# Feed-forward of a fused layer: unit weights multiplied on GpSimd, rows normalised on ScalarE, routing in two parts, loads reordered

### What does this kernel compute?

```
gate = xf @ Wg + bg                                # 8 experts, the best 6 kept
w    = softmax over the kept, columns 0..5 that are kept
g, u = xf @ Wgate + bgate, xf @ Wup + bup          # 6 routed units, 256 -> 128
eo   = (silu(g) * u) @ Wdown + bdown
routed_out = sum over units of eo * w
share = silu(xf @ Ws_up + bs_up) @ Ws_down + bs_down   # 2 shared units
x = layernorm(x + routed_out + share)
```

### What was edited?

GpSimd instead of VectorE multiplies each routed unit by its weight, so `hidden` has four buffers, and the low part of a unit follows the multiplication of the next. VectorE's routing is cut into two parts, behind units 4 and 5. Layer norm's subtraction and multiplication of `z`, two passes on GpSimd, become four ScalarE activations with scale and shift. Low rows come after the last unit's gate on VectorE, and TensorE waits for them only before the last two matmuls of unit 0. SP stores the last attention batch's rows behind the load of `y_tok` for batch 2 and the weights of batch 1.

```diff
@@ -41,7 +41,7 @@
 BLOCKS = 4
-ROUTE_STEPS, ROUTE_EXP = 17, 4
+ROUTE_STEPS, ROUTE_EXP, ROUTE_HALF = 17, 4, 10
 SLOTS = 32
@@ -137,7 +137,7 @@
         y_tok, y_res = x_t[:].rearrange("p c s -> p (c s)").rearrange("p (t d) -> p t d", t=TT), x_b
-        y_blk = view(0, DC * SEQ).rearrange("p (j d q) -> p j d q", j=4, d=DC)
+        y_blk = view(12288, DC * SEQ).rearrange("p (j d q) -> p j d q", j=4, d=DC)
         b_rows = q_lo[:, 0].rearrange("p a m -> p (a m)").rearrange("p (t n) -> p t n", t=TT)
@@ -145,7 +145,7 @@
         tanh_pre = view(11264, 2 * SEQ).rearrange("p (m q) -> p m q", m=2)
-        hidden = view(12288, 2 * SEQ).rearrange("p (m q) -> p m q", m=2)
+        hidden = view(0, 4 * SEQ).rearrange("p (m q) -> p m q", m=4)
         w_g = sb("w_g", [P, DC, SLOTS])
@@ -233,7 +233,7 @@
         gated = sems("gated", 2)
-        h_set = sems("h_set", 2)
+        shared_set, h_set = sems("shared_set", SHARED), sems("h_set", 2)
         h_hi_set = sems("h_hi_set", 2)
@@ -413,8 +413,6 @@
             sp.dma_start(y_res[:].rearrange("p t d -> p (t d)"), x1_dram[0]).then_inc(y_res_loaded, 16)
-            x1_out(last, BATCH + 1)
-            sp.wait_ge(x1_stored, 16 * BATCH + 16)
@@ -431,7 +429,7 @@
             def weights_ahead(b):
-                nb, made = sp.snap(b + 1), [sp.snap(b * (UNITS // 2) + k + 2) for k in range(2)]
+                nb, made = sp.snap(b + 1), [sp.snap(b * (ROUTED // 2) + k + 1) for k in range(2)]
                 weights_out(nb)
@@ -439,7 +437,7 @@
             def last_weights_in(b):
-                used = sp.snap(sp.snap(b - 1) * (UNITS // 2) + UNITS // 2)
+                used = sp.snap(sp.snap(b - 1) * (ROUTED // 2) + ROUTED // 2)
                 for s in h_set:
@@ -455,6 +453,8 @@
             weights_ahead(0)
+            x1_out(last, BATCH + 1)
+            sp.wait_ge(x1_stored, 16 * BATCH + 16)
             with sp.Fori(1, BATCH - 2) as b:
@@ -690,7 +690,15 @@
-            def product(dst, w, unit):
+            def product(dst, w, unit, late=None):
+                if late is not None:
+                    for d in range(DC):
+                        pe.matmul(dst, w[:, 0, d, unit], y_hi[:, d], start=(d == 0), stop=False)
+                        pe.matmul(dst, w[:, 1, d, unit], y_hi[:, d], start=False, stop=False)
+                    pe.wait_ge(y_lo_set, late)
+                    for d in range(DC):
+                        mm = pe.matmul(dst, w[:, 0, d, unit], y_lo[:, d], start=False, stop=(d == DC - 1))
+                    return mm
                 for d in range(DC):
@@ -722,7 +730,6 @@
                 pe.wait_ge(y_hi_set, b1)
-                pe.wait_ge(y_lo_set, b1)
                 for u in range(UNITS):
@@ -730,7 +737,7 @@
                     if u < SHARED:
-                        product(bank[u % 2][:], w_sh_v, u).then_inc(pre[u % 2], 1)
+                        product(bank[u % 2][:], w_sh_v, u, b1 if u == 0 else None).then_inc(pre[u % 2], 1)
                     else:
@@ -839,8 +846,8 @@
-            def normalise_rows(M):
-                act.wait_ge(shift_set, M.b1)
+            def normalise_rows(made):
+                act.wait_ge(shift_set, made)
                 for q in range(TT):
@@ -876,7 +883,7 @@
                         if M is not None and M.pair == PAIRS - 1:
-                            normalise_rows(M)
+                            normalise_rows(M.b1)
                     if Q is None:
@@ -951,11 +958,14 @@
                 def split_hi(u):
-                    act.wait_ge(h_set[u % 2], at[u // 2 + 1])
+                    if u < SHARED:
+                        act.wait_ge(shared_set[u], b1)
+                    else:
+                        act.wait_ge(h_set[u % 2], at_e[u // 2])
...
                         act.wait_ge(down, act.snap(b * UNITS + (u - 2 if u >= 3 else (-1, 0, -2)[u])))
-                    act.copy(h_hi[:, SLOT[u]], hidden[:, u % 2]).then_inc(h_hi_set[u % 2], 1)
+                    act.copy(h_hi[:, SLOT[u]], hidden[:, u % 4]).then_inc(h_hi_set[u % 2], 1)
@@ -989,8 +999,12 @@
                         weights_high()
-                    if u == (3 if first else 5) and more:
+                    if u == 5 and more:
                         odds_of(act.snap(b + 1))
+                    if u == 4 and not first:
+                        normalise_rows(act.snap(b + BATCH))
+                    if u == 7 and first:
+                        normalise_rows(BATCH)
                 split_hi(UNITS - 1)
@@ -1005,6 +1019,7 @@
             ff_batch(BATCH - 1, False, False)
+            normalise_rows(2 * BATCH)
@@ -1109,8 +1124,8 @@
-            def shifts(M):
-                dve.wait_ge(rstd_set, dve.snap(2 * M.b + 2))
+            def shifts(n):
+                dve.wait_ge(rstd_set, dve.snap(2 * n + 2))
                 dve.scalar_tensor_tensor(out=shift[:], in0=mv[:, :, 0], scalar=-1.0, in1=rstd[:], op0=ALU.mult,
@@ -1139,7 +1154,7 @@
                         if M is not None and M.pair == PAIRS - 1:
-                            shifts(M)
+                            shifts(M.b)
                     else:
@@ -1199,53 +1214,56 @@
-            def route(b, src):
+            def route(b, src, part):
...
+                if part == 0:
+                    dve.wait_ge(routed, dve.snap(b + 1))
...
+                    assert steps[0] == ROUTE_HALF
+                else:
+                    dve.wait_ge(odds_set, dve.snap(b + 1))
...
+                    assert steps[0] == ROUTE_STEPS
...
@@ -1258,7 +1276,8 @@
             scaled(items[6])
-            route(0, bank[4])
+            route(0, bank[4], 0)
+            route(0, bank[4], 1)
@@ -1299,42 +1318,41 @@
                     dve.wait_ge(tanh_set[u % 2], at[u // 2 + 1])
-                    if u >= 2:
-                        dve.wait_ge(h_hi_set[u % 2], at[u // 2])
-                    dve.wait_ge(h_lo_set[u % 2], at[u // 2 + 1])
-                    op = dve.scalar_tensor_tensor(out=hidden[:, u % 2], in0=tanh_pre[:, u % 2], scalar=1.0,
+                    if u >= 2 or not first:
+                        dve.wait_ge(h_lo_set[u % 2], at[u // 2])
+                    op = dve.scalar_tensor_tensor(out=hidden[:, u % 4], in0=tanh_pre[:, u % 2], scalar=1.0,
                                                   in1=half_pre[:, u % 2], op0=ALU.add, op1=ALU.mult)
                     if u < SHARED:
-                        op.then_inc(h_set[u % 2], 1)
-                        if u == 1:
-                            if not first:
-                                down_rows(dve.snap(b - 1))
+                        op.then_inc(shared_set[u], 1)
+                        if u == 1 and not first:
+                            down_rows(dve.snap(b - 1))
                         continue
                     op.then_inc(silu_set[u % 2], 1)
-                    if u == UNITS - 1 and more:
-                        low_rows(dve.snap(b + 1))
                     dve.wait_ge(silu_set[u % 2], at_e[u // 2])
-                    dve.scalar_tensor_tensor(out=hidden[:, u % 2], in0=bank[2 + u % 2][:], scalar=b_up[:, u:u + 1],
-                                             in1=hidden[:, u % 2], op0=ALU.add, op1=ALU.mult).then_inc(gated[u % 2], 1)
+                    dve.scalar_tensor_tensor(out=hidden[:, u % 4], in0=bank[2 + u % 2][:], scalar=b_up[:, u:u + 1],
+                                             in1=hidden[:, u % 4], op0=ALU.add, op1=ALU.mult).then_inc(gated[u % 2], 1)
                     if first and u == 2:
...
                         residual(items[7])
-                        route(dve.snap(b + 1), bank[5])
-                    dve.wait_ge(gated[u % 2], at_e[u // 2])
-                    e = u - SHARED
-                    dve.wait_ge(w_loaded[e // 2], dve.snap(32 * b + 32))
-                    dve.tensor_tensor(hidden[:, u % 2], w_b[e // 2][:, e % 2], hidden[:, u % 2], ALU.mult)\
-                       .then_inc(h_set[u % 2], 1)
-                    if u == 4 and more and not first:
-                        route(dve.snap(b + 1), bank[5])
-                    if u == 6 and ahead:
-                        rows_cut(2 if first else dve.snap(b + 2))
+                        route(1, bank[5], 0)
+                    if first and u == 4:
+                        route(1, bank[5], 1)
+                        some_stats(items[7], 0)
                     if first and u == 5:
-                        some_stats(items[7], 0)
                         some_stats(items[7], 2)
...
                         all_means(items[7])
+                    if first and u == 7:
+                        shifts(BATCH - 1)
+                    if u == 3 and not first:
+                        shifts(dve.snap(b + BATCH - 1))
+                    if u in (4, 4 + 1) and more and not first:
+                        route(dve.snap(b + 1), bank[5], u - 4)
+                    if u == 6 and ahead:
+                        rows_cut(2 if first else dve.snap(b + 2))
+                    if u == UNITS - 1 and more:
```

(101 more changed lines are left out.)

### What did one profiled run look like?

One profiled execution on the slowest core, in us unless ns is written; L12 is line 12 of the kernel. 1 busy time (PEld: TensorE's weight loads), 2 busy tenths in 40 slices (PEclk: granted clock), 3 DMA queues, 4 the chain that ended last, 5 costly groups with the idle time before them and its releaser, 6 DMA issues.

```text
span 1262.4 us, 18898 instructions
## 1 busy us (share of the span) xinstructions
PE 1142.1 (90%) x5552; PEld 772.3 (61%) x5552; DVE 1036.5 (82%) x1425; ACT 688.6 (55%) x1593; POOL 676.2 (54%) x503
## 2 busy tenths in 40 slices
PE   6799999999999999999999999999766988889985
PEld 4555565565565655555565565565346877778774
DVE  4698989899899988989998998999546678687774
ACT  3466566566665755666665666667432444334442
POOL 2356565665665665656665666666524443444434
PEclk9999999999999999999999999999888899899898
DMA  9278787788878878887887887888841434534420
GB/s 326 63 184 194 174 197 180 189 200 201 206 183 198 199 182 192 202 204 175 207 198 183 200 193 192 200 187 203 213 124 54 78 99 111 107 86 105 107 69 33
DMA packets 143423, 208.25 MB, mean 165 GB/s; under 512 B 32800, under 2 KB 102176, under 8 KB 142880
## 3 DMA queue, kind: packets, MB, share of 16 engines
q1 hardware_dynamic: 141104, 201.90, 66.5%
q10 hardware_dynamic: 2288, 5.99, 1.7%
HBM read 56.28 MB, written 9.96 MB: 52 GB/s over the span
## 4 chain that ended last, share of the span: by engine, by line
PE 40%; SPq 24%; DVE 14%; issue 9%; DMA 7%; POOL 3%; ACT 2%; POOLq 0%; DVEq 0%; ACTq 0%
SPq L339 21%; PE u_bank L541 9%; DMA arena<-arena 5%; DVE arena L1076 5%; PE s_bank L695 4%; PE s_bank L696 3%; PE s_bank L697 3%; PE s_bank L579 3%; PE q_bank L511 3%; PE s_bank L581 3%; PE s_bank L580 3%; DVE neg_max L1129 2%; PE z_bank L713 2%; PE z_bank L715 1%; PE z_bank L714 1%
## 5 line engine op out<-in xcount | busy, mean ns | idle before, releaser
L872 ACT ACTIVATE arena<-s_bank,neg_max 128x512 f32<-128x512 f32 x512 | 347.8, 685 | 199.1 <-DVE neg_max L1129 193.7
L1129 DVE TENSOR_REDUCE neg_max<-s_bank 128x2 f32<-128x1024 f32 x256 | 307.0, 1199 | 49.7 <-PE s_bank L581 48.4
L1076 DVE STREAM_TRANSPOSE arena<-arena 128x1024 f32<-128x1024 f32 x256 | 315.6, 1233 | 5.5 <-DMA arena<-arena 4.9
L1389 POOL TENSOR_TENSOR q_lo<-roped,q_hi 128x512 fp32r<-128x512 f32 x128 | 167.7, 1310 | 202.2 <-ACT q_hi L815 202.2
L541 PE MATMUL u_bank<-arena,v_lat 128*64 128x512 f32 x1024 | 251.9, 614 | 26.3 <-DMA arena<-arena 26.2
L579 PE MATMUL s_bank<-k_split,q_hi 128*128 128x512 f32 x512 | 214.7, 419 | 9.2 <-issue 3.9
L581 PE MATMUL s_bank<-k_split,q_lo 128*128 128x512 f32 x512 | 201.3, 393 | 0.0
L580 PE MATMUL s_bank<-k_split,q_hi 128*128 128x512 f32 x512 | 200.6, 392 | 0.0
L1448 POOL TENSOR_TENSOR u_lo<-arena,u_hi 128x512 fp32r<-128x512 f32 x64 | 89.1, 1392 | 184.2 <-ACT u_hi L958 184.1
L541 PEld LDWEIGHTS u_bank<-arena,v_lat 128*64 128x64 f32 x1024 | 63.1, 137 | 149.6 <-issue 112.7
L579 PEld LDWEIGHTS s_bank<-k_split,q_hi 128*128 128x128 f32 x512 | 96.0, 188 | 78.9 <-POOL q_lo L1389 37.2
(11 more groups left out here) (146 smaller groups left out, 2100.9 us busy)
## 6 DMA issues: line engine op xcount, KB each, us to landing
arena<-arena SPq DMA_DIRECT2D x1024, 128.0 KB, 2.4
inv_b<-inv_scratch SPq DMA_DIRECT2D x128, 128.0 KB, 3.6
arena<-w_scratch SPq DMA_DIRECT2D x48, 256.0 KB, 9.8
x_t<-in_xT SPq DMA_DIRECT2D x8, 512.0 KB, 5.7
x_b<-in_x SPq DMA_DIRECT2D x8, 512.0 KB, 6.2
k_split<-k_split ACTq DMA_DIRECT2D x16, 256.0 KB, 4.9
x_scratch<-z SPq DMA_DIRECT2D x8, 512.0 KB, 4.1
x_t<-x_scratch SPq DMA_DIRECT2D x8, 512.0 KB, 14.1
```

What stands on the lines that cost most here:

```text
L872: e = act.activation(probs[:, k % 2, m * SEQ:(m + 1) * SEQ], s_bank[k % 2][:, m], ACT.Exp, bias=neg_max[:, S.buf, j:j + 1], accum_out=sums ...
L1076: dve.transpose(rows[:, k // 2, 8 * (k % 2):8 * (k % 2) + 8], probs[:, k % 2].rearrange("p (a g c) -> p a g c", a=8, g=4)).then_inc(turned ...
L1129: dve.tensor_reduce(neg_max[:, S.buf, 2 * k:2 * k + 2], s_bank[k % 2][:], AX.X, ALU.max, negate=True).then_inc(rowmax[k], 1)
L1389: pool.tensor_tensor(q_lo[:, Q.buf, h], roped[:, h], q_hi[:, Q.buf, h].bitcast(F32), ALU.subtract)\
```

### How long did it take before?

| what | value |
|---|---|
| median of 3 runs | 1261.48 us (1260.39 to 1264.99) |
| the profiled execution | 1264.56 us, span 1262.4 us |
| busy share PE / DVE / ACT / POOL | 90% / 82% / 55% / 54% |
| mean granted clock of TensorE, 1020 to 1220 us | 0.91 to 0.97 per stretch of 40 us |
| PE busy in 40 us, 1020 to 1180 | 35.4 |
| PE busy in 940 to 980 | 26.9, clock 0.85 |
| first silu of batch 1, 3 and 7 on VectorE | at 983.82, 1061.12 and 1215.74 us: 38.65 us a batch |

### What was expected?

TensorE was taken to set the feed-forward's pace, with transfers started from the low rows bounding next. Gains of 20 us in batches, 7 in batch 0 and 2 at the end made 29 of 1261.5: 1233 us predicted, range 1219 to 1249.

### Faster or slower?

Faster: a run takes 0.76% less time than it did.

| | before | after |
|---|---|---|
| median | 1262.58 us (1260.39 to 1265.33, 5 runs) | 1252.4 us (1251.63 to 1255.69, 5 runs) |
| ratio to before | | 0.9924, 95% interval 0.9901 to 0.9948 |
| span of the profiled execution | 1262.4 us | 1250.4 us |

What follows compares the result with a forecast made beforehand.

Steps and rivals of the forecast that it cites:

- The two stops of TensorE, 3.0 us at the low rows and 1.6 us at a gate: Feed-forward, every batch: TensorE stands still before the first product and before a product of unit 7, together 4.6 of 38.65 us.
- VectorE should end its low rows 2.5 to 3 us earlier: Feed-forward batch: with six multiplications of 1.0 us gone and half the router behind unit 5, low rows end 2.5 to 3 us earlier.
- 2.9 us a batch, seven times, 20 us: Feed-forward: of 4.6 us of TensorE stops a batch, 2.9 come back, seven times; unit 5's low part and router transfers keep the rest.
- Batch 0, net 7 us: Batch 0: TensorE's 11.0 us stop goes as rows load first, but batch 1 waits some 4 us for the store; net 7 us.
- The end, 2 us: Very end of the kernel: one of the two GpSimd passes of 2.2 us goes, gaining 2 us.
- The sign: Whole kernel: faster by over 0.5% at chance 0.93, within 0.5% at 0.04, slower at 0.03.
- the way to the other side: Each batch: GpSimd's longer chain makes units' last products over 4 us late, time about 1268 us; slower had chance 0.03.

### Why the gain was a third of the forecast

**The main cause.** VectorE's chain of dependent work, which closes the loop of a batch, did not get shorter: 21.0 us before, 21.0 to 21.6 after, where the forecast took 2.5 to 3 us off it. A batch of the feed-forward is a loop: VectorE's low rows of batch b, the regrouping of batch b+1's rows and TensorE's products up to its router matmuls, and from there VectorE's chain of units, router, cut and low rows. The first stretch took a mean of 17.8 us before (16.2 to 18.8, the shortest at a granted clock of 1.00) and 16.9 after; here lie 4.4 of the 5.8 us won in batches 2 to 6. The second took 21.0 us before in each batch that cut rows, and 21.0 to 21.6 in all but one of those after. The six multiplications did leave VectorE, 3.4 us of them inside the chain, but three things filled their place: the last unit's gate, 0.75 us, now stands ahead of the low rows; the second router part, moved behind unit 5, grew from 1.5 to 3.1 us beside GpSimd's passes; and the rows to be cut were loaded up to 3.0 us too late, as their load stands in the queue behind the regrouping and the weights. TensorE, meanwhile, got a new stop of up to 3.2 us for unit 5's low part. With the multiplication put back on VectorE and the rest of the change kept, the kernel took 1252.0 us against 1252.4: that move gave nothing, and the 10 us are the rest's (four ScalarE activations for the normalisation, the order of loads, the late wait for low rows, the split router), which no run separates.

**The two stops of TensorE, 3.0 us at the low rows and 1.6 us at a gate.** Right that they would nearly go: 15.2 and 7.9 us in 200 us became 1.0 and 0. But a stop that goes is not time that comes back. Where only the stop for unit 5 was taken away it went from 16.0 to 0.7 us, the one at the low rows came back with 18.8 us, and the time was 1255.8 us.

**VectorE should end its low rows 2.5 to 3 us earlier.** This is the step that failed: their chain took 21.0 to 21.6 us after, against 21.0 before. It was reckoned from the operations that left, at their length in the kernel before; what stayed was taken as fixed, the gate that came in was put at nothing, and the slack of the load was not looked at (before, the rows landed at about 1088.0 us for a cut at 1090.63). Two kinds of tiny operations of the router went from 0.28 and 0.18 us to 1.00 and 1.17 with GpSimd passes beside them, and to 2.17 and 1.21 where unit 5's low part was made there too. With the multiplications back on VectorE the two router parts and the low rows in the chain took 7.8 us, with them on GpSimd 10.3, so of the 3.0 us moved 2.5 came back. Not all of this is new with the change: the second router part took 2.5 us with them on VectorE as well, and the low rows had been as slow (1212 ns a pass) before the change. The forecast feared a stretch of GpSimd's passes only.

The Trainium skill says in "SBUF — State Buffer", section "Who interferes with whom", that a VectorE instruction with two inputs in SBUF contends with a GpSimd instruction that reads SBUF, and that the order of issue decides which of two blocks. The trace agrees for the multiplication of the router's weights, which reads two tiles in SBUF: it ended at 1113.99 us, GpSimd's pass beside it at 1113.86; and the gate, with one input in PSUM, kept its 0.75 us throughout. The cast behind it has one input and was stretched as well, to 1.17 us, and ended at 1115.20, GpSimd's next pass at 1115.16; so in these traces one input in SBUF did not keep an operation free of GpSimd.

**2.9 us a batch, seven times, 20 us.** Measured: 1.2 us in each of five batches and 1.8 us lost in batch 1. Three limits of almost one length stand in a batch: VectorE's chain, the loads ahead of the cut, and the stop for unit 5. Leaving out the loads for units 6 and 7 gave some 4 us (1248.5). Taking away the stop gave nothing (1255.8), nor did taking it away together with most of the second router part (1259.1). With the stop and the loads both taken away the kernel took 1256.7 us, and with that router part out as well 1243.1 on the same chip, with batches of 34.7 us at the full clock: the part that was worth nothing is worth 13.6 us once the others are free. The forecast had named the transfers and unit 5's low part as what would bound next, but gave them only 1.7 us together.

**Batch 0, net 7 us.** Measured 2.7: 4.5 won in batch 0, 1.8 lost in batch 1. VectorE's wait of 10.9 us for the rows did go, and it did wait 6.3 us for the store in batch 1. What was not seen is that GpSimd's low parts of `w_out` now stand behind a unit's multiplication: TensorE now stands 4.3 us before its first down product (2.1 before the change), until the first of them ends at about 945.8 us, and 1.6 and 2.4 us for units' low parts. This is read from the trace and not tried.

**The end, 2 us.** Measured 0.6 from the last low rows on. Both GpSimd passes went, 1.9 us each there, and not one of 2.2; the four ScalarE activations took 2.1. So the normalisation is shorter: 6.6 us from GpSimd's operation on `rstd` to the end of the span, 8.2 before. But from the last gate to VectorE's last sum of rows it is 7.4 us instead of 4.9, as multiplication and low parts now follow each other on GpSimd; these two together lost 1 us, and the units ahead of them won 1.7. With the multiplication on VectorE the stretch from the last low rows was 47.6 us, against 52.0.

**The sign, and the way to the other side.** Faster was right, and no batch of the changed kernel was late by over 4 us through GpSimd; its chain cost TensorE up to 3.2 us a batch and took back more than half of what the two stops gave (16.0 of 22.1 us in 200). What stays open is the granted clock: in the kernel with all three limits freed, batches took 34.7 us at 1.00 and 36.2 at 0.95. Before the change, TensorE stood 3.03 us up to 1057.8 and then worked on at 1.00; it stood 3.04 us up to 1095.0 and then had 0.50 for the next 3 us and 0.65 for 4 more. So a stop of one length costs more in one batch than in another, part of the 4.4 us may be the clock's, and no run shows what chooses.

### What carries over to other kernels?

Before counting a stop of the busiest engine as won, close the loop: add up the chain that ends in the next iteration's first input, and see what stands second and third; where three limits lie within a microsecond or two, freeing one gives little or nothing, and an experiment has to free them together to be read. Count also what the change puts into the chain by a new order. Work moved from VectorE to GpSimd is not all gone from VectorE's time if both read SBUF (here 2.5 us of 3.0 came back): put VectorE's chain of short dependent operations where GpSimd is idle, or leave the work where it was. And when an engine gets faster in a loop, look at when its loads land, not only at whether it waits for them now.

### What did the runs show of the hardware?

- A VectorE operation on 128 x 24 elements took 0.18 us alone and up to 1.2 us with GpSimd passes of 1.3 us beside it, so a short operation can pay nearly a whole pass; the router's second part, eight small operations, went from 1.5 to 4.3 us.
- The load of 512 KB of rows took 15.5 us from issue to landing in the batch from 1055 us before, and 16.2 us in the batch from 1084 us after: it is issued behind 16 transfers of 32 KB and two of 256 KB on one queue, and the mean busy share of the DMA engines in that batch was 0.41. In the changed kernel TensorE already used the rows of the 16 transfers at 1103.82 us and the load was issued at 1104.18, so what it shared the queue with were the two of 256 KB and what followed. With those two left out it landed 3.5 to 3.6 us after its issue in four batches.
- TensorE's granted clock was 1.00 in some batches and 0.91 to 0.96 in others of the same kernel, and the same 200 matmul records of the kernel before were busy 32.6 us in the one and 34.1 to 35.2 in the other. Such a batch took 37.25 us at 1.00 and 39.82 at 0.91.
